# A recurrent cell's step: the order of two sigmoids and a tanh on ScalarE, and of five products on TensorE

### Which function is being tuned?

```python
def cell(h, x):
    gi = x @ W_ih + b_ih
    gh = h @ W_hh + b_hh
    i_r, i_z, i_n = jnp.split(gi, 3, axis=-1)
    h_r, h_z, h_n = jnp.split(gh, 3, axis=-1)
    r = jax.nn.sigmoid(i_r + h_r)
    z = jax.nn.sigmoid(i_z + h_z)
    n = jnp.tanh(i_n + r * h_n)
    h_new = (1.0 - z) * n + z * h
    return (h_new, h_new)
```

### What was edited?

ScalarE gives out the tanh before z's sigmoid. VectorE's scan to the state's high part waits for `z_ok` as well as for `tanh_ok`. TensorE does three of n's four low-weight products ahead of the wait for `hlo_ok`, and the fourth behind r's four products with the state's low part. No arithmetic is added or left out.

```diff
             def act_step(t, par, u):
                 act.wait_ge(r_ps, t + 1)
                 nc.scalar.activation(rrow[:, :, 2], ps_r[:, gate_cols(par, u)], ACT.Sigmoid, scale=inv_s).then_inc(r_ok, 1)
+                act.wait_ge(npre_ok, t + 1)
+                nc.scalar.activation(before(par, u)[:, :, 0], npre[:, :, 2], ACT.Tanh, scale=inv_s).then_inc(tanh_ok, 1)
                 act.wait_ge(z_ps, t + 1)
                 nc.scalar.activation(zrow[:, :, 2], ps_z[:, gate_cols(par, u)], ACT.Sigmoid, scale=neg_s).then_inc(z_ok, 1)
-                act.wait_ge(npre_ok, t + 1)
-                nc.scalar.activation(before(par, u)[:, :, 0], npre[:, :, 2], ACT.Tanh, scale=inv_s).then_inc(tanh_ok, 1)
...
-            def product(gate, w, part, hp, at, last=None):
+            def product(gate, w, part, hp, at, last=None, some=slice(0, KC * KC)):
...
+                for c, k in [(c, k) for c in range(KC) for k in range(KC)][some]:
...
-                product(2, wlo, 0, hp, at)
+                product(2, wlo, 0, hp, at, some=slice(0, 3))
                 pe.wait_ge(hlo_ok, t + 1)
                 product(0, whi, 1, hp, at, r_ps)
+                product(2, wlo, 0, hp, at, some=slice(3, 4))
                 product(2, whi, "both", hp, at, n_ps)
...
                     dve.wait_ge(tanh_ok, t + 1)
+                    dve.wait_ge(z_ok, t + 1)
                     v.tensor_tensor_scan(flat(part[:, 0, :, :]), flat(zrow[:, :, :]), flat(hold), 0.0,
                                          ALU.mult, ALU.add).then_inc(hhi_ok, 1)
```

More of the change, by code:

```diff
@@ L850, in accumulate @@
                 mm.then_inc(acc_ok, 1)
-            def product(gate, w, part, hp, at, last=None):
[L854 to L864, removed]
+            def product(gate, w, part, hp, at, last=None, some=slice(0, KC * KC)):
+                for c, k in [(c, k) for c in range(KC) for k in range(KC)][some]:
+                    lhsT = w[:, k, gate * H + c * P:gate * H + (c + 1) * P]
+                    if part == "both":
+                        rhs = hp[:, :, k * B:(k + 1) * B, 2].rearrange("p a b -> p b a")
+                        o = n_out4[:, c, :, 0:2]
+                    else:
+                        rhs = hp[:, part, k * B:(k + 1) * B, 2]
+                        o = n_out4[:, c, :, 0] if gate == 2 else (ps_r, ps_z)[gate][:, at + c * B:at + (c + 1) * B]
+                    mm = nc.tensor.matmul(o, lhsT, rhs, start=False, stop=(last is not None and k == KC - 1),
+                                          skip_group_check=True)
                 if last is not None:
```

### What did one profiled run look like?

The page is one execution under the profiler, slowest core; times in us unless marked ns, Lnnn a source line. Parts: engine busy times, 40 slices in busy tenths (PEclk is TensorE's granted clock), DMA queues, the critical chain, the costliest instruction groups (busy, mean ns, idle before and its releaser), DMA issues.

```text
span 686.0 us, 24458 instructions
## 1 busy us (share of the span) xinstructions
PE 512.8 (75%) x10059; PEld 477.1 (70%) x10124; DVE 474.6 (69%) x2039; ACT 304.9 (44%) x1317; POOL 98.4 (14%) x239
## 2 busy tenths in 40 slices
PE   2001666636989978997999799789979987998872
PEld 2000444415979878986998699789969987988851
DVE  5999999985774687378547846873785478456642
ACT  4179666553543434443534344344434434433422
POOL 2230000022020023003100400220041014000102
PEclk9555555556555555555555555555555555555555
DMA  9113000000000000000000000000000000000000
GB/s 319 81 61 123 1 1 3 1 0 1 3 2 3 3 3 2 3 11 3 3 10 3 2 3 10 3 3 3 11 2 2 11 3 3 2 11 3 3 10 8
DMA packets 8327, 12.58 MB, mean 18 GB/s; under 512 B 764, under 2 KB 6936, under 8 KB 8216
## 3 DMA queue, kind: packets, MB, share of 16 engines
q1 hardware_dynamic: 8072, 10.50, 4.4%
q10 hardware_dynamic: 144, 0.52, 0.4%
HBM read 9.98 MB, written 1.05 MB: 16 GB/s over the span
## 4 chain that ended last, share of the span: by engine, by line
PE 56%; DVE 27%; ACT 10%; issue 5%; POOL 1%; DMA 1%; SPq 0%; DVEq 0%; POOLq 0%; ACTq 0%
PE pk L863 26%; PE pk L844 11%; DVE hit L1023 5%; PE psA L781 4%; DVE bigS L1273 4%; PE pk L781 3%; ACT rrow L620 2%; DVE npre L1266 2%; PE psB L766 2%; PE psB L820 2%; ACT w_d L497 2%; ACT wq L497 2%; DVE sg L1037 2%; DVE hpart L1276 2%; DVE hpart L1271 2%
## 5 line engine op out<-in xcount | busy, mean ns | idle before, releaser
L863 PE MATMUL pk<-hpart,whi 128*128 128x4 f16 (+1 forms) x5120 | 228.4, 167 | 22.3 <-DVE hpart L1276 22.2
L863 PEld LDWEIGHTS pk<-hpart,whi 128*128 128x128 f16 x5120 | 195.8, 103 | 24.7 <-DVE hpart L1276 24.5
L863 PE MATMUL pk<-hpart,wlo 128*128 128x4 f16 x3072 | 184.5, 168 | 9.9 <-DVE hpart L1271 9.4
L863 PEld LDWEIGHTS pk<-hpart,wlo 128*128 128x128 f16 x3072 | 153.3, 108 | 15.0 <-DVE hpart L1271 11.8
L844 PEld LDWEIGHTS pk<-gin,ident 128*128 128x128 f32 x512 | 133.7, 322 | 22.2 <-DVE npre L1266 4.5
L844 PE MATMUL pk<-gin,ident 128*128 128x16 f32 x512 | 126.0, 326 | 17.8 <-DVE npre L1266 15.8
L1266 DVE TENSOR_TENSOR_SCAN npre<-rrow,pk 128x24 f32<-128x24 f32 x256 | 52.1, 204 | 124.9 <-ACT rrow L620 124.3
L620 ACT ACTIVATE rrow<-pk 128x8 f32<-128x8 f32 x256 | 46.7, 182 | 200.0 <-PE pk L863 199.4
L1271 DVE TENSOR_TENSOR_SCAN hpart<-zrow,bigS 128x24 f16<-128x24 f32 x256 | 58.6, 229 | 42.1 <-ACT bigS L624 40.3
L671 PE MATMUL psA<-onesb,hit 128*128 128x1 bf16 x512 | 33.7, 170 | 58.1 <-DVE hit L1023 54.6
L622 ACT ACTIVATE zrow<-pk 128x8 f32<-128x8 f32 x256 | 46.6, 182 | 60.3 <-PE pk L863 59.1
(11 more groups left out here) (222 smaller groups left out, 772.4 us busy)
## 6 DMA issues: line engine op xcount, KB each, us to landing
w_g<-in_L_ffn_w_gate_dram SPq DMA_DIRECT2D x2, 1024.0 KB, 5.8
w_u<-in_L_ffn_w_up_dram SPq DMA_DIRECT2D x2, 1024.0 KB, 6.9
w_d<-in_L_ffn_w_down_dram SPq DMA_DIRECT2D x2, 1024.0 KB, 7.5
xs<-in_x_dram SPq DMA_DIRECT2D x4, 256.0 KB, 6.4
out_dram<-res SPq DMA_DIRECT2D x32, 32.0 KB, 1.6
whh<-in_L_cond_W_hh_dram SPq DMA_DIRECT2D x1, 768.0 KB, 9.7
wih<-in_L_cond_W_ih_dram SPq DMA_DIRECT2D x1, 768.0 KB, 10.9
cond_bc<-in_cond_dram ACTq DMA_DIRECT2D x1, 512.0 KB, 5.2
```

The lines of the kernel that those rows point to most:

```text
L863: mm = nc.tensor.matmul(o, lhsT, rhs, start=False, stop=(last is not None and k == KC - 1), skip_group_check=True)
```

### What were the times without the change?

| what | value |
|---|---|
| time, median of 3 | 687.46 us (687.37 to 687.64) |
| the profiled execution: its time, its span | 687.84 us, 686.0 us |
| PE busy | 512.8 us (75%) |
| PEld busy | 477.1 us (70%) |
| DVE busy | 474.6 us (69%) |
| ACT busy | 304.9 us (44%) |
| POOL busy | 98.4 us (14%) |
| the chain that ended last, by engine | PE 56%, DVE 27%, ACT 10%, issue 5% |

### What was expected?

A loop of latencies was taken to bound short steps, TensorE long ones. Both reorderings together bring 0.02 to 0.04 us a short step; 65 times 0.03 is 2.0 us, giving 685.4 us, range 683.4 to 687.7 us.

### Did it help?

Slower: a run takes 2.2% more time than it did.

The changed kernel took 703.07 us (median of 4, 702.92 to 704.14) against 687.55 us for the kernel before: ratio 1.0224, 95% interval 1.0206 to 1.0242. It is 15.5 us slower. The profiled execution took 702.99 us with a span of 701.2 us.

The account below looks back on a forecast made before the run.

Parts of the forecast that it names:

- Where it acts: Short steps gain, at least the 65 of 256 where the preload waited for npre; long steps, with TensorE busy throughout, gain nothing.
- The swap on ScalarE: Tanh given out first starts some 0.05 us sooner; z's sigmoid follows by 0.07 us; the swap alone wins 0.01 us.
- The new state needs both results: At the next state, z's sigmoid ends 0.04 us after the tanh and both are needed, giving back nearly all the win.
- One product fewer ahead of the low part's wait: On TensorE, r's low-part products could start at 426.27, bringing r and npre 0.01 to 0.0275 us earlier.
- The strongest way to the other side: r's products stall at the low part's wait, z's sigmoid ends later: 0.02 us in 100 steps, 689.5 us; slower by over 0.2%: 0.13.

### Why was the prediction wrong?

**Main cause.** I predicted 685.4 us, a gain of 2 us, and the changed kernel took 703.07 us. The change made z's sigmoid the last of the two results that VectorE's scan to the new state needs, and wrote the wait for it second. The trace of the changed kernel shows what becomes of the two waits: the one written first, for the tanh, stays on the scan itself, and the one written second, at line 1271, is an instruction of its own ahead of it on VectorE's sequencer (DVEq; count, then shortest, median and longest duration in ns):

```profile
L1271 DVEq EVENT_SEMAPHORE  x256: 21/21/21, 170.3 to 675.5; - x128
```

These are the 256 further instructions (24458 to 24714). The separate wait is thus the one that is released last, and only behind it does the scan start. As means over 142 steps that grew by 0.05 to 0.12 us, the wait's record starts 0.036 us behind the end of z's sigmoid and the scan 0.065 us behind that, 0.101 us in sum. In the kernels with such a wait, no scan starts less than 0.063 us behind it. In the kernel before, where the scan waits for the tanh alone, it starts 0.033 us behind the tanh's end. Three runs show that the place of the late wait is the cause. With the two waits written in the other order and nothing else changed the kernel took 692.42 us, and the scan started 0.034 us behind the last end. With one wait, for z's sigmoid, it took 690.69 us, at 0.032 us. The kernel before with the same second wait, on a sigmoid that had ended 0.10 us ahead of the tanh, took 688.83 us, 1.0005 of its own time, at 0.033 us. That the 0.065 us are time in which the sequencer takes up the scan is inferred; the trace shows the two starts and not what lies between.

The Trainium skill's page "Perfetto Trace Analysis", section "Identifying Dependency Chains", says that an instruction which waits on several engines may have wait instructions put in ahead of it. Here both semaphores are ScalarE's, and the trace has such an instruction all the same, one for each of 256 steps. The same page, under "Per-engine timelines", draws a VectorE instruction as decoded and pushed into a wait queue before its semaphore comes, but a sequencer-only instruction as holding the sequencer until it is released. The 0.034 us with the late wait on the scan and the 0.101 us with the early one on it agree with that.

Point by point:

- Where it acts: short steps were to gain, steps that TensorE fills not to change. The second half was right: the steps that TensorE fills are as long as before. The number of steps was too small. I took the 65 steps in which the preload showed a wait for npre; 158 of 256 steps changed by over 0.05 us, some of 2.7 us among them. A step in which TensorE has no listed wait can still begin its products at the moment the new state arrives: in the median of the 158 steps its first weight load starts 0.05 us behind the scan's end.
- The swap on ScalarE: I had z's sigmoid follow the tanh by 0.07 us and end 0.04 us after it, a gain of 0.01 us. This term was mis-sized, with its sign. 0.07 us is how closely the tanh followed a sigmoid; the sigmoid follows the tanh by 0.12 us. The tanh did start 0.05 us sooner (0.238 instead of 0.286 us behind npre), but z's sigmoid ended 0.07 us behind its end, and npre to scan grew from 0.526 to 0.550 us. The swap alone, with one wait, took 691.61 us, 1.0055 of before.
- The new state needs both results: I counted this as the later of two ends and put the second wait at nothing. This step failed and holds most of the loss: 0.070 of the 0.082 us in one of the 142 steps. Of the 15.5 us, 10.7 come back with the order of the two waits alone and 12.4 with one wait; over 1 us of the difference between these two is that of the number of instructions, as told below.
- One product fewer ahead of the low part's wait was to bring r 0.01 to 0.0275 us earlier. The size was right at its lower end: the next r comes 0.013 us sooner behind the scan (0.994 to 0.981). But I counted it as a gain of the step, and it is one only where the tanh hangs on r alone. Under the old order of ScalarE the tanh stands behind z's sigmoid, which came 0.014 us later, and npre to tanh grew from 0.286 to 0.313 us: TensorE's order alone took 690.35 us, 1.0031 of before. Under the new order it seems a small gain: without it the changed kernel went from 1.0224 to 1.0238 of before, and the kernel with one wait from 1.0034 to 1.0055. The intervals of both pairs overlap; the means from the scan to the next r (0.981 and 0.994, 0.980 and 0.991) have the same sign in both.
- The strongest way to the other side was a stall at the low part's wait and z's sigmoid behind the tanh, 0.02 us in 100 steps, 689.5 us. The second half of it did happen, at 0.024 us a step. Of the first, r's products did not come later but earlier; z's sigmoid came 0.014 us later. Both together are far from 703 us, as the wait was missing from this too.

Sixteen of the 158 steps grew by 0.12 us or more, 3.7 us in sum. Seven of them, 2.5 us in sum, have a further cause. The same seven grew with the waits exchanged (2.2 us) and in the kernel before with a second wait (1.5 us, and four other steps became shorter by 0.9 us); with one wait none did. Count VectorE's instructions in a trace in order, its sequencer's included (2490 before, 2746 with the second wait). In the kernels with 2746, the 64th or one of those that follow it at distances of 128 lies in each of the seven steps; in the kernel before, one lies in each of the four. In one of the seven, the scan to the new state stands at such a place and starts 0.417 us behind the wait ahead of it instead of 0.065 us. So further instructions, early or late, move a delay at each 128th place into other steps. Steps with such a place make 1.3 us of the 1.8 us by which the 256 steps with the waits exchanged are longer than those with the single one. What VectorE does at such a place stays open.

### What carries over to other kernels?

When a change makes an instruction wait on a second semaphore, ask which of the two comes last and put that one on the instruction itself; here that meant writing its wait first. Or, where one engine gives out both results in order, wait for the later one alone. Here the order was the difference between 703.07 and 692.42 us, the single wait that between 703.07 and 690.69 us, with the same work on every engine. Reordering two short operations on one engine is worth the shift of the last end that the consumer needs, with the distance measured for the new order and not for the old one. A result that comes sooner pays only if the operation behind it isn't held by another one.

### What did the runs show of the hardware?

- A wait instruction of its own costs nothing that the runs resolve when its semaphore is early (1.0005, 0.9996 to 1.0015, for 256 of them) and 0.07 us each when it is the last to be released. With the waits exchanged its semaphore's producer ended 0.067 us ahead of the other one, and the scan lost 0.002 us at most (0.034 against 0.032).
- On ScalarE the 128x8 tanh starts 0.07 us behind the sigmoid, but the sigmoid starts 0.12 us behind the tanh. The tanh took 216 ns ahead of the sigmoid and 208 ns behind it, the sigmoid 164 ns behind the tanh and 182 ns ahead of it. The two differ in more than their function: the sigmoid reads a PSUM tile and the tanh an SBUF tile. The runs don't separate the two.
- In the traces of all eight kernels, the 64th instruction of VectorE's list and each 128th behind it can come late. Where one stands right behind a wait instruction, four or six times a trace, it starts 0.415 to 0.435 us behind that. In the changed kernel the scan to the new state starts 0.063 to 0.067 us behind its wait in 244 of 256 steps.
- The mean granted clock of TensorE differed between executions of one and the same kernel (0.62 and 0.52 after the change), with no difference in time. The slices of the page of after, and of that of before:

```profile
PEclk9999999998555555555555555555555555555555
```

```profile
PEclk9555555556555555555555555555555555555555
```

The upper level (2.4 GHz) holds for the first ten slices of forty in one and for the first alone in the other, then the lower one (1.2 GHz). In the first nine slices VectorE is the busiest engine; TensorE is busy for some 20% of the first and hardly in the next two. The first r's sigmoid comes at 169.3 us with either clock, and in the steps behind it the clock is at the lower level in both.
